# Queries and cross attention as one stage: loads by need, biases on TensorE, live list early

**Profile.** The page is one execution under the profiler, slowest core; times in us unless marked ns, Lnnn a source line. Parts: engine busy times, 40 slices in busy tenths (PEclk is TensorE's granted clock), DMA queues, the critical chain, the costliest instruction groups (busy, mean ns, idle before and its releaser), DMA issues. The chain is left out here.

```text
span 980.2 us, 13516 instructions
## 1 busy us (share of the span) xinstructions
PE 883.5 (90%) x4736; PEld 743.3 (76%) x4736; DVE 485.0 (49%) x1032; ACT 242.8 (25%) x512; POOL 276.3 (28%) x230
## 2 busy tenths in 40 slices
PE   3497899999998997699994979999999999989997
PEld 2386788888886855555553769999999999957886
DVE  4973344444444745556542876223223223247777
ACT  2120332233332226256562330000000000042221
POOL 0601632222221100422221222343343525003333
PEclk9797799999999998589996889999999999999999
DMA  8040401111110002544512210212122120000001
GB/s 327 5 140 36 150 9 55 43 53 43 53 43 1 1 0 76 130 99 104 126 35 68 65 34 11 86 43 78 50 63 65 45 84 0 0 1 1 22 22 43
DMA packets 49737, 56.62 MB, mean 58 GB/s; under 512 B 5536, under 2 KB 34080, under 8 KB 49184
## 3 DMA queue, kind: packets, MB, share of 16 engines
q1 hardware_dynamic: 47648, 55.89, 19.1%
q0 software_dynamic: 2048, 0.20, 0.2%
HBM read 41.20 MB, written 2.10 MB: 44 GB/s over the span
## 5 line engine op out<-in xcount | busy, mean ns | idle before, releaser
L1368 DVE SCALAR_TENSOR_TENSOR acc<-ps,w,acc 128x384 f32<-128x384 f32 x128 | 78.7, 618 | 180.7 <-PE ps L1445 180.7
L1095 DVE CUSTOM_DVE_ANT_0 ps<-ps,tri 128x128 f32<-128x128 f32 (+3 forms) x128 | 62.4, 506 | 54.0 <-PE ps L962 53.8
L1445 PE MATMUL ps<-expert_hi,xn3T_hi 128*128 128x384 f32 x256 | 87.4, 341 | 0.0
L1445 PE MATMUL ps<-expert_hi,xn3T_lo 128*128 128x384 f32 x256 | 87.2, 341 | 0.0
L1445 PE MATMUL ps<-expert_lo,xn3T_hi 128*128 128x384 f32 x256 | 87.2, 340 | 0.0
L1445 PE MATMUL ps<-Wv_hi,xn3T_hi 128*128 128x384 f32 x256 | 85.6, 335 | 0.0
L1445 PE MATMUL ps<-Wv_hi,xn3T_lo 128*128 128x384 f32 x256 | 85.6, 334 | 0.0
L1445 PE MATMUL ps<-Wv_lo,xn3T_hi 128*128 128x384 f32 x256 | 85.6, 334 | 0.0
L1659 DVE SCALAR_TENSOR_TENSOR x<-ps,w,x 128x512 f32<-128x512 f32 x96 | 68.3, 749 | 19.6 <-PE ps L1564 19.6
L962 PE MATMUL ps<-k,q 96*128 96x128 f32 (+3 forms) x128 | 54.2, 437 | 17.2 <-DMA k<-kT_hi 10.1
L1574 ACT COPY qkT<-ps 128x512 f32<-128x512 f32 x4 | 2.2, 594 | 261.2 <-PE ps L1515 261.2
(11 more groups left out here) (315 smaller groups left out, 2172.5 us busy)
## 6 DMA issues: line engine op xcount, KB each, us to landing
ctx_raw<-in_ctx_dram SPq DMA_DIRECT2D x10, 1024.0 KB, 5.1
mask_rows<-in_mask_dram SPq DMA_DIRECT2D x4, 1024.0 KB, 9.5
q<-qT_hi SPq DMA_DIRECT2D x32, 128.0 KB, 2.4
k<-kT_hi SPq DMA_DIRECT2D x32, 128.0 KB, 2.7
expert_raw<-in_qp_dram SPq DMA_DIRECT2D x16, 256.0 KB, 2.9
expert_raw<-in_kp_dram SPq DMA_DIRECT2D x16, 256.0 KB, 3.3
expert_raw<-in_vp_dram SPq DMA_DIRECT2D x16, 256.0 KB, 3.8
expert_out_raw<-in_op_dram SPq DMA_DIRECT2D x16, 256.0 KB, 4.3
```

The costliest lines, as they stand in the source:

```text
L1095: dve.tensor_tensor_reduce(out=ps[:, ROW + t % 2, 0:n], in0=ps[:, ROW + t % 2, 0:n], in1=tri[:, S - n:S], scale=1.0, scalar=LOWEST, op0=AL ...
L1368: dve.scalar_tensor_tensor(out=y[:, t], in0=ps[:, (t + 4) % 8, 0:Q3], scalar=w[:, t, bass.ds(r * 2 + (j - 2), 1)], in1=y[:, t], op0=ALU.mu ...
L1445: ins = pe.matmul(ps[:, (t + 4) % 8, 0:Q3], a[:, d, tile(t)], b[j][:, d], start=i == 0, stop=i == 3 * DC - 1)
```

**Starting point.**

| what | value |
|---|---|
| time, median of 3 runs | 984.33 us (978.96 to 984.71) |
| time of the profiled execution | 982.08 us |
| its span | 980.2 us |
| TensorE busy over the span | 883.5 us (90%) |
| VectorE, ScalarE, GpSimd busy | 485.0, 242.8, 276.3 us |
| TensorE busy in 30 to 40 us, granted clock | 2.79 us, 0.76 |
| TensorE busy in 90 to 100 us, granted clock | 2.53 us, 0.50 |
| TensorE busy in 110 to 190 us, granted clock | 80.00 us, 1.00 |

**Reference program.**

```python
x = x + xattn(layernorm(x), ctx, ctx, mask, Wq, bq, Wk, bk, Wv, bv)   # 2 x 512 queries, 8192 keys, D = 512
x = x + attn(layernorm(x), ...)                                        # 16 causal heads
x = x + ffn(layernorm(x), ...)                                         # routed experts

def xattn(query, key, value, mask, Wq, bq, Wk, bk, Wv, bv):
    q, k, v = query @ Wq + bq, key @ Wk + bk, value @ Wv + bv
    scores = where(mask, q @ k.T / sqrt(D), -inf)
    return softmax(scores) @ v
```

**Patch.** Both functions become one stage. The loads start in the order bq, bk, Wq, Wk, x in two halves, four mask tiles (each with a buffer of its own), Wv, bv. The biases come as rows of 128, are turned into columns and multiplied on TensorE with the turned weights (`side`). ScalarE writes the normalized x. GpSimd reduces two of the four mask tiles by additions. The live list is made after the fourth of eight query products. The constant c comes from 16 products of 512 columns, turned back in the first block. The addition of bv to x and the split of Wv stand behind GpSimd's first block. The first block is written out ahead of the loop. The semaphores of the stage are cleared in one go at its end.

```diff
+                for i, n in enumerate(("bq", "bk")):
+                    sp.dma_start(brow[i * DC:(i + 1) * DC], io[n].rearrange("(c p) -> c p", p=P)).then_inc(b_in, 16)
+                for i, n in enumerate(("Wq", "Wk")):
+                    sp.dma_start(wraw[:, i], io[n].rearrange("(c p) e -> p c e", p=P)).then_inc(w_in[i], 16)
+                for b in range(B):
+                    sp.dma_start(x[:, b * QT:(b + 1) * QT], xs[b]).then_inc(x_in[b], 16)
+                for t in range(QT):
+                    sp.dma_start(mask_rows[t], io["mask"].rearrange("(t p) k -> t p k", p=P)[t]).then_inc(mask_in[t], 16)
...
+                count = blocks(sp)
                 load(0)
-                count = taken(sp, load)
+                load(1)
...
+                for t in (1, 2):
+                    pool.wait_ge(mask_in[t], 16)
+                    words = mask_rows[t].bitcast(I32).rearrange("p (b w) -> p b w", b=NB)
+                    n = KB // 8
+                    while n >= 2:
+                        link(pool.tensor_tensor(words[:, :, 0:n], words[:, :, 0:n], words[:, :, n:2 * n], ALU.add))
+                        n //= 2
+                    pool.tensor_copy(red_pair[:, t - 1], words[:, :, 0:2]).then_inc(red_p, 1)
...
+                count = blocks(pool)
+                pool.wait_ge(c_ready, 2)
+                step(1)
...
+                for t in range(NT):
+                    link(pool.tensor_tensor(x[:, t], x[:, t], bv[:], ALU.add))
...
+                def side(w):
+                    n = 0
+                    for e in range(DC):
+                        for a in range(2):
+                            ins = pe.matmul(ps[0:2, GB + w], bcol[:, (1 - w) * DC + e], wT[a][w][e], start=n == 0,
+                                            stop=n == 2 * DC - 1)
+                            n += 1
+                    ins.then_inc(side_ready, 1)
...
+                side(0)
+                pe.wait_ge(w_lo, 2 * DC)
+                side(1)
+                product(0)
+                product(1)
...
+                for i in range(2 * DC):
+                    query(i)
+                    if i < DC:
+                        turn_norm(QT + i)
+                    if i == DC - 1:
+                        pe.wait_ge(red_v, 2)
+                        pe.wait_ge(red_p, 2)
...
+                        ins.then_inc(any_ready, 1)
+                pe.wait_ge(chl_ready, 1)
+                for half in range(2):
+                    n = 0
+                    for d in range(DC):
+                        for h in (xnThi, xnTlo):
+                            ins = pe.matmul(ps[0:2, MB + half], chl[:, d], h[:, d, half * 512:half * 512 + 512], start=n == 0,
+                                            stop=n == 2 * DC - 1)
+                            n += 1
+                    ins.then_inc(c_ready, 1)
...
+                count = blocks(pe)
                 for g in range(DC):
                     turn(1, 0, g)
-                count = taken(pe, step)
+                pe.wait_ge(g_lo, 2 * DC)
+                pe.wait_ge(c_copied, 2)
+                step(1)
+                taken(pe, count, step)
...
-                def dots(which):
-
-                    for j in range(DC):
-                        link(dve.tensor_tensor_reduce(out=dot[:], in0=wraw[:, 1 - which, j], in1=brows[:, which], scale=1.0,
-                                                      scalar=0.0, op0=ALU.mult, op1=ALU.add,
-                                                      accum_out=colsum[:, which * DC + j:which * DC + j + 1]))
...
+                for i in range(2 * DC):
+                    query_lo(i)
+                    if i < DC:
+                        norm_lo(QT + i)
+                    if i == 1:
+                        seen(3)
+                    if i == DC - 1:
+                        live_blocks()
...
+            T["front_sems"] = []
+            cross_attention(nc, T, io)
+            reusable_last(nc, T["front_sems"])
```

More of the change, by code:

```diff
@@ L41, in sem, with reusable_last @@
     def sem(self, name):
-        return self.ctx.enter_context(self.nc.semaphore(name))
+        if self.used is None:
+            return self.ctx.enter_context(self.nc.semaphore(name))
+        self.used.append(self.nc.alloc_semaphore(name=name))
+        return self.used[-1]
+def reusable_last(nc, sems):
+    numbers = [(sem.name, sem.num) for sem in sems]
+    nc.clear_and_free_semaphores(sems)
+    for name, num in numbers:
+        nc.release_semaphore(nc.alloc_semaphore(name=f"{name}_cleared", num=num))
 def chained(eng, sem):
@@ L60, in apart, with cross_attention @@
     eng.sem_inc(waited, 1)
[L63 to L81, removed]
-    with ExitStack() as ctx:
[L83 to L92, removed]
+def cross_attention(nc, T, io):
+    with ExitStack() as ctx:
+        m = Mem(nc, ctx, T["front_sems"])
+        ps, x, ident, acc = T["ps"], T["x"], T["ident"], T["acc"]
+        m_run, l_run = T["m_run"], T["l_run"]
+        xn = acc
+        ghi, glo = m.sb("g_hi", [P, DC, B * S], F32R), m.sb("g_lo", [P, DC, B * S], F32R)
+        wThi, wTlo = ghi, glo
+        live = m.sb("live", [P, NB + 2], I32)
+        with ExitStack() as early:
+            e = Mem(nc, early)
+            mask_a = e.sb("mask_rows_a", [P, 2, KEYS], U8)
+            wraw = e.sb("wraw", [P, 2, DC, D])
+            mask_b = e.sb("mask_rows_b", [P, 2, KEYS], U8)
+            Mhi, Mlo = (e.sb(f"M_{h}", [P, DC, D], F32R) for h in ("hi", "lo"))
+            xnThi, xnTlo = (e.sb(f"xnT_{h}", [P, DC, B * S], F32R) for h in ("hi", "lo"))
+        mask_rows = [mask_a[:, 0], mask_a[:, 1], mask_b[:, 0], mask_b[:, 1]]
+        raw = m.sb("ctx_raw", [P, B, KC, D])
+        cThi, cTlo = m.sb("ctxT_hi", [P, B, DC, KB], F32R), m.sb("ctxT_lo", [P, B, DC, KB], F32R)
+        chi = m.sb("ctx_hi", [P, B, KC, D], F32R)
+        clo = m.sb("ctx_lo", [P, B, KC, D], F32R)
+        bias = m.sb("mask_bias", [P, QT, KB])
+        pThi, pTlo = (m.sb(f"probsT_{h}", [P, 2, KB], F32R) for h in ("hi", "lo"))
+        p = m.sb("probs", [P, 2, KB])
+        mask = m.sb("mask_block", [P, QT, KB], U8)
+        rmax = m.sb("rmax", [P, NT])
+        shift, corr, rsum = (m.sb(n, [P, NT, NB + 1]) for n in ("shift", "corr", "rsum"))
+        sides = p[0:2]
+        crow = acc[0:2, 6:8].rearrange("p t d -> p (t d)")
+        bv, brow = m.sb("bv_rows", [P, D]), m.sb("bias_chunks", [2 * DC, P])
+        bcol, bprod = m.sb("bias_columns", [P, 2 * DC, 2], F32R), m.sb("bias_products", [P, DC])
+        colsum, wgcol, bb = m.sb("colsum", [P, 2, DC]), m.sb("g_bias", [P, DC]), m.sb("bb", [P, 1])
@@ L396, in taken, with tile @@
                     pass
-            return count
+        def tile(t):
+            return slice(t * P, (t + 1) * P)
         with nc.Block() as block:
@@ L492, in _ @@
                 pe.sem_inc(pv_ready, NT)
+                pe.wait_ge(ident_set, 1)
+                pe.wait_ge(b_in, 32)
+                pe.transpose(ps[:, COLS, 0:2 * DC], brow[:], ident[0:2 * DC, 0:2 * DC]).then_inc(b_turned, 1)
+                for i in range(2 * DC):
+                    w, e = divmod(i, DC)
+                    pe.wait_ge(w_in[w], 16)
+                    if i >= 2:
+                        pe.wait_ge(w_lo, i - 1)
+                    for d in range(DC):
+                        ins = pe.transpose(ps[:, XW + i % 2, d * P:(d + 1) * P], wraw[:, w, d, e * P:(e + 1) * P], ident[:])
+                    ins.then_inc(w_turned, 1)
@@ new lines, in _ @@
+                wT = [[[h[:, (w * DC + e) // 2, (e % 2) * 512:(e % 2) * 512 + 512] for e in range(DC)] for w in range(2)]
+                      for h in (wThi, wTlo)]
+                def side(w):
[6 more added lines that the diff above has]
+                    ins.then_inc(side_ready, 1)
@@ new lines, in product @@
+                def product(i):
+                    if i >= 2:
+                        pe.wait_ge(m_lo, i - 1)
+                    n = 0
+                    for e in range(DC):
+                        for a, b in halves:
+                            ins = pe.matmul(ps[:, MB + i % 2], wT[a][0][e][:, i * P:(i + 1) * P], wT[b][1][e], start=n == 0,
+                                            stop=n == 3 * DC - 1)
+                            n += 1
+                    ins.then_inc(m_ready, 1)
@@ new lines, in turn_norm, with query @@
+                def turn_norm(t):
+                    pe.wait_ge(xn_ready, t + 1)
+                    if t >= 2:
+                        pe.wait_ge(x_lo, t - 1)
+                    for d in range(DC):
+                        ins = pe.transpose(ps[:, XW + t % 2, d * P:(d + 1) * P], xn[:, t, d * P:(d + 1) * P], ident[:])
+                    ins.then_inc(x_turned, 1)
+                def query(i):
+                    half, j = divmod(i, DC)
+                    if j == 0:
+                        pe.wait_ge(x_lo, (half + 1) * QT)
+                    if i >= 2:
+                        pe.wait_ge(g_lo, i - 1)
```

(124 more changed lines are left out.)

383 lines of the change are left out of this document (140 added, 243 removed).

**Effect.** Faster: a run takes 3.3% less time than it did.

The kernel after takes 951.62 us (median of 4 runs, 944.41 to 953.06) against 982.97 us for the kernel before beside it (978.96 to 984.71): a ratio of 0.9672, 95% interval 0.9612 to 0.9732, 31.4 us less. The profiled execution took 953.06 us with a span of 951.2 us, 29.0 us less than the span before.

A forecast was written before the change was run, and what follows sets the result against it. TensorE's order up to the first score product at 105.34 us was the bound; 14 + 4 + 7 + 6 less 9 gave 22 us, plus some 4 for the clock: 958 us, range 947 to 970.

The forecast's parts named there:

- 9 us for added work: On the path to the first score: 16 wide bias products, small transposes and the live list's VectorE chain cost 9 us together.
- 4 us for the clock: First block of cross attention: TensorE, no longer idle, should start it at the higher clock, some 4 us gained.
- The path: TensorE up to cross attention's first score product at 105.34 us: the gain is what that start moves forward.
- 14 for VectorE: Before the first score: taking the bias dot products off VectorE removes TensorE's 14.0 us wait, all 14 us gained.
- 4 for Wk: At the start: loading Wk ahead of x removes about 4 of the 4.6 us TensorE waits for Wk.
- the bias products: Added on TensorE's path: 16 wide products for the biases, costing 4 us, up to 7 at the lower clock.
- the small transposes: Added on TensorE's path: small transposes, costing 1 us.
- The live list and the first load: List built between query products, so the first context load lands under their second half: about 7 of 7.5 us gained.
- The 2 us: During the query products: VectorE's live list chain precedes later query splits, for which TensorE may stand 2 us.
- The constant c: After the query products: 16 wide products replace 64 of two columns, 4 us instead of about 10, giving back 6.
- The rival: GpSimd's mask additions and 4 MB of masks delay the live list to 85 us; time near 982; within 1%: 0.06.

**Why the prediction was right, and where its sum was off.**

The forecast was 958 us and the measured time 951.62: the direction and the path were right, and the gain of 31.4 us was larger than the 26 that were forecast. The 26 were a sum of gains of 31 us, less 9 us for added work, plus 4 us for the clock.

**The path.** The forecast said that only the start of the first score product moves, and that the rest of the kernel follows as it is. It moved by 29.7 us (105.34 to 75.60 us) and the span of the profiled execution by 29.0. The 29.7 us are made up so: the first query product comes 17.6 us earlier (58.19 to 40.62), the query products take 1.9 us longer, c takes 6.1 us less, and from the end of c to the first score product it is 8.0 us less (13.4 to 5.4). The forecast's terms up to the first query product (14 for VectorE, 4 for Wk, less 5 to 8 for the bias products and the small transposes) come to 10 to 13 us; so what it missed lies there.

**The main cause: a VectorE instruction that stood still beside GpSimd.** Half of the gain is one conflict. In the kernel before, VectorE's bias dot products, which read two operands from SBUF, met GpSimd's addition of bv to x and its split of Wv; each of three dots ended only about 0.5 us behind the GpSimd instruction that was running when it began, and lasted 9.26, 2.25 and 4.86 us (GpSimd's: 9.27, 2.24 and 4.82) instead of 0.69, and TensorE waited 14.0 us for what came behind them. In the kernel before with nothing changed but a wait that holds GpSimd back until four dots are done, the dots took 0.69 us, TensorE's wait fell to 0.2, and the time was 967.89 us, 16.3 less than the kernel before took beside it. The Trainium skill, page "SBUF — State Buffer", section "Who interferes with whom", says that a VectorE instruction with two inputs in SBUF contends with a GpSimd instruction that reads SBUF, and that the second to come stands until the first is finished. The trace agrees, pair by pair. The forecast put 14 us on this, which is right. What it did not see is that the change removes the conflict twice, by the dots on TensorE and by GpSimd's later place: with GpSimd's work put back to its early place in the kernel after, the time stayed at 951.56 us, and its query products took 1.2 us longer.

**The live list and the first load.** The forecast was about 7 us. With the live list put back behind the last query product, TensorE waited 8.3 us for the context and the time rose by 5.8 us to 957.42, at the edge of the noise. Right in kind and size. The 2 us that the forecast set against it, for queries that stand while VectorE makes the list, were not there: no such wait is in the profile. No run keeps the two stages apart with the rest of the change, so what joining them alone gives is not shown.

**The constant c.** The forecast was 6 us; the stretch fell from 9.8 us (82.14 to 91.9) to 3.7. That is the size that was forecast. With c made again from 64 products of two columns in the kernel after, its stretch took 11.2 us and the time rose by 7.5 us to 959.16, of which a wait of up to 3.5 us belongs to the way that c was read there. The forecast gave the loading of weights as the reason for the 10 us; it is not all of it, since the clock fell during the narrow products, from 1.00 at the start of the stretch to 0.50 towards its end, in the kernel before and with the products put back. At the 0.10 us apart at which they came there at clock 1.00 (20 in the two microseconds from 84 us), 64 of them would take 6.4 us, an estimate; so about 3.4 of the 9.8 us were the clock.

**Wk ahead of x.** The forecast was 4 us, read from the wait of 4.6 us for Wk. In the kernel before this order alone is worth nothing (985.04 us, ratio 1.0021), because VectorE made the statistics of x before the low halves of Wk, so that x, now later, held up TensorE instead. It is worth something only together with the change's new order on VectorE, all weights first: there, with nothing of GpSimd in its way, Wk behind x makes the first score 2.8 us later, and the time 948.45 instead of 946.49 us, which the intervals do not separate. So the term was at most 2 to 3 us and not 4, and it belongs to the order of VectorE's program as much as to the loads. In the profiled execution of the kernel after it was nothing: with Wk put behind x there, the first query product came at 40.60 us instead of 40.62 and the time was 950.53 us, since what the load order gained was lost again to GpSimd's mask additions (below).

**The step that failed: the clock.** The forecast added about 4 us because TensorE, no longer idle, should start the first block at the higher clock. In the profile of the kernel after it does not, and the step gave nothing: the granted clock is 0.53 from 76 to 82 us, and it was 0.56 in the first six microseconds of the first block before (105 to 111 us). The long wait for the context was gone, but two short ones for the copies of the turned block, 1.5 and 1.6 us, left TensorE busy for 2.87 of 6 us. With extra products put into these gaps the clock stayed at 1.00 and the first twelve score products took 2.9 us instead of 5.3. So 2.4 us were to be had there, and the change did not bring them in that execution. What decides is not settled. Six of the profiled kernels have these same two gaps: in four of them the clock fell (the kernel after, and it with Wk behind x, with GpSimd's additions to x early, and the one with later mask additions but only 2 of 16 bias products), and in the two with later mask additions and all bias products it stayed at 1.00. In one of these two TensorE was busy for 2.88 of 6 us ahead of the first score, practically the same.

**What covered the failure: the cost of the bias products.** The forecast charged 4 us, up to 7, for 16 bias products; with 1 us for small transposes and 2 for the list its charges come to 7 to 10, and it took 9. The bias products do fill 5.4 us of TensorE (16.75 to 22.11 us). But with 14 of the 16 left out of the kernel that begins the mask additions later, the first weight product started 3.5 us earlier and the first query product only 1.6 (37.11 instead of 38.67 us): TensorE ran its next products at the lower clock instead, and reached the normalized x when that had just been made. Their price in these profiles is 1.6 us; the times (948.03 against 946.49 us) cannot tell, as the clock then fell in the first block of the one and not of the other. So most of the charge of 9 us did not come, and neither did the 4 us for the clock: that the total was near is in part two errors of opposite sign.

**What is left over.** The traces show where the rest of the 17.6 us ahead of the first query product lies. TensorE's waits before its first weight product fell from 16.5 to 9.1 us: the 4.6 us for Wk are gone, those for VectorE's low halves of the weights fell from 5.7 to 2.0, and the first load takes 7.1 instead of 6.2. Of these 7.4 us the bias products took 5.4, so that the first weight product came 2.2 us earlier (22.11 instead of 24.27 us). From there to the first query product it took 18.5 instead of 33.9 us: the wait of 14.0 us and 1.4 more. The forecast had no term for the low halves; no run changes VectorE's order alone.

**The rival.** What the forecast named against itself, GpSimd's mask additions delaying the live list to 85 us, did not come: they ended at 32.7 us and were needed at 53.6. They did harm elsewhere, by the conflict once more: a VectorE instruction of four elements, on the way to the normalized x, took 1.83 us beside them instead of 0.16 in the profile of the kernel after; TensorE waited 1.3 us, its clock was 0.61 and 0.54 from 30 to 34 us, and the way from the first weight product to the first query product took 18.5 us instead of 16.3. With the additions held back behind that instruction the kernel took 946.49 us; with the turns of the first block under the products for c as well, it is 944.93 us, ratio 0.9614 (0.9587 to 0.9641), the lowest median measured here. The three intervals overlap, that of the kernel after included, so the order of these kernels rests on their profiles.
